# Two steps less lag between the stages of a mixture-of-experts software pipeline

**Profile.** The page is one execution under the profiler, slowest core; times in us unless marked ns, Lnnn a source line. Parts: engine busy times, 40 slices in busy tenths (PEclk is TensorE's granted clock), DMA queues, the critical chain, the costliest instruction groups (busy, mean ns, idle before and its releaser), DMA issues. The chain is left out here.

```text
span 1213.3 us, 33822 instructions
## 1 busy us (share of the span) xinstructions
PE 1068.4 (88%) x11683; PEld 733.6 (60%) x11683; DVE 879.7 (73%) x2948; ACT 818.5 (67%) x2658; POOL 661.1 (54%) x1070
## 2 busy tenths in 40 slices
PE   6699994799999998798899999997996778799996
PEld 4467673377777776465577777775663577654442
DVE  4799997588888886374788888885547312079998
ACT  3688883588888887323888988884327403178886
POOL 1578995788888886111888888882106300002222
PEclk9899997799999998989999999998997899899998
DMA  7000000112222121311112111111001486600000
GB/s 232 2 2 11 11 2 1 27 45 55 57 52 54 45 46 45 117 32 34 41 44 47 45 44 45 45 45 27 1 1 44 92 194 137 142 5 16 16 18 18
DMA packets 69566, 58.79 MB, mean 48 GB/s; under 512 B 42262, under 2 KB 53442, under 8 KB 69122
## 3 DMA queue, kind: packets, MB, share of 16 engines
q1 hardware_dynamic: 69411, 56.83, 19.3%
HBM read 29.40 MB, written 2.38 MB: 26 GB/s over the span
## 5 line engine op out<-in xcount | busy, mean ns | idle before, releaser
L1168 PE MATMUL psum<-wa_wqkv,wa_hT 128*128 128x512 f32 x384 | 189.8, 603 | 4.4 <-DVE wa_tmp L1032 3.2
L1124 ACT ACTIVATE wa_p<-psum,wa_nb 128x128 f32<-128x128 f32 x512 | 183.7, 398 | 4.3 <-DVE wa_nb L1048 4.2
L1048 DVE CUSTOM_DVE_ANT_0 psum<-psum,wa_bias 128x128 f32<-128x128 f32 x512 | 133.0, 323 | 51.2 <-PE psum L1197 51.2
L1014 POOL TENSOR_TENSOR wa_p<-wa_p,wa_rrs 128x512 f32<-128x512 f32 x128 | 133.2, 1040 | 47.7 <-DVE wa_rrs L1057 47.7
L1594 POOL TENSOR_TENSOR ex_total<-ex_total,mod 128x128 f32<-128x128 f32 x32 | 15.5, 485 | 218.3 <-DVE ex_total L1722 218.3
L1124 ACT ACTIVATION_READ_ACCUMULATOR wa_p<-psum,wa_nb 128x1 f32 x512 | 122.2, 239 | 0.0
L1840 PE MATMUL psum<-ex_wc,ex_hT 128*128 128x512 f32 x256 | 117.6, 602 | 3.4 <-DVE ex_yw L1705 2.2
L1769 ACT ACTIVATE ex_yw<-psum,ex_w 128x128 f32<-128x128 f32 x384 | 106.7, 400 | 20.1 <-DVE ex_w L1698 7.4
L985 POOL TENSOR_TENSOR wa_qr<-wa_qr,wa_tmp 128x512 f32<-128x512 f32 x64 | 81.8, 1278 | 64.3 <-DVE wa_tmp L1032 64.3
L1134 ACT ACTIVATE wa_pT<-psum 128x512 f32<-128x512 f32 x128 | 76.6, 598 | 39.7 <-PE psum L1177 39.7
L1381 ACT ACTIVATE ml_gelu<-psum,ml_b 128x512 f32<-128x512 f32 (+1 forms) x48 | 32.9, 685 | 85.0 <-PE psum L1408 71.6
(11 more groups left out here) (256 smaller groups left out, 2978.2 us busy)
## 6 DMA issues: line engine op xcount, KB each, us to landing
wa_vm<-wa_v SPq DMA_DIRECT2D x127, 128.0 KB, 2.3
cv_toep<-cv_zpad SPq DMA_DIRECT2D x32, 256.0 KB, 4.5
cv_toep<-cv_zpad SPq DMA_DIRECT2D x16, 512.0 KB, 6.9
wa_tabs<-in_rotations_dram SPq DMA_DIRECT2D x2, 2048.0 KB, 8.2
wa_rows<-y_rows SPq DMA_DIRECT2D x31, 128.0 KB
wa_rows<-y_rows SPq DMA_DIRECT2D x31, 127.0 KB
x_rows<-in_L_attn_x_dram SPq DMA_DIRECT2D x4, 512.0 KB, 6.0
out_dram<-x_rows SPq DMA_DIRECT2D x32, 64.0 KB, 1.5
```

What stands on the lines that cost most here:

```text
L1014: nc.gpsimd.tensor_tensor(p, p, cols_bc(rrs[:, t % 2, r, :], P), ALU.mult)\
L1048: m = nc.vector.tensor_tensor_reduce(out=s, in0=s, in1=edges, scale=-1.0, scalar=MAX_FLOAT, op0=ALU.add, op1=ALU.min, accum_out=nb[:, t % ...
L1124: e = nc.scalar.activation(pr[:, t % 2, r, h, :], sim_bank[r][:, P * h:P * h + P], ACT.Exp, bias=nb[:, t % 2, r, h:h + 1], scale=-1.0, acc ...
L1168: nc.tensor.matmul(bank, hT[:, t % 3, :], wqkv[:, INNER * k:INNER * k + INNER], start=True, stop=True).then_inc(done.sem, 1)
```

**Timings so far.**

| | before |
|---|---|
| median of 3 runs | 1215.1 us (1211.1 to 1217.58) |
| the profiled execution | 1215.1 us, its span 1213.3 us |
| TensorE busy | 1068.4 us (88%) |
| VectorE busy | 879.7 us (73%) |
| ScalarE busy | 818.5 us (67%) |
| GpSimd busy | 661.1 us (54%) |
| up matmuls (L1840) | 117.6 us, 603 ns each |
| relu on ScalarE (L1769) | 106.7 us |
| halving sums (L1722) | 78.4 us |

**Reference program.**

```python
def _L1_ffn_ref(tokens, gate_w, expert_w, expert_b):
    logits = jnp.einsum('bsh,eh->bse', tokens, gate_w)
    weights = jax.nn.softmax(logits, axis=-1)
    top2_w, top2_idx = jax.lax.top_k(weights, 2)
    flat = tokens.reshape(b * s, h)
    flat_w = top2_w.reshape(b * s, 2)
    flat_idx = top2_idx.reshape(b * s, 2)
    y = jax.nn.relu(jnp.einsum('nh,edh->ned', flat, expert_w) + expert_b[None, :, :])
    sel = jnp.take_along_axis(y, flat_idx[:, :, None], axis=1)
    out = jnp.sum(sel * flat_w[:, :, None], axis=1)
...
h = _layernorm(x, axis=-1) * (1 + ca) + sa
x = x + ga * _L1_attn_ref(h, ...)          # a causal convolution with softmax weights
h = _layernorm(x, axis=-1) * (1 + cb) + sb
x = x + gb * _L1_ffn_ref(h, ...)
```

**Patch.** Every stage from the turn to the residual runs earlier by one to two steps against the normalization. Counted from the step of a group's first relu (UP_LAG), the gate (PE), the top values, the exponential and the weights stay where they are; the turn and the copy of `hT` (`columns`) move from five steps ahead of it to four, and `columns` moves behind the second halving in VectorE's list; the normalization moves from ten steps ahead to eight. In the seam EARLY goes from 6 to 4, and the total number of steps from 44 to 42, so that the first relu stays in the first step behind the convolution's last residual.

```diff
--- before.py
+++ after.py
@@ -1495,7 +1495,7 @@
     GT = 4
     PER_BANK = NE // 4
     ROUNDS_BEFORE = 10
-    UP_LAG = 2 * GT + 2
+    UP_LAG = 2 * GT
     sb = c.sb(ctx)
     w_in = sb("ex_w_in", [P, NE, E])
     wT, wc = sb("ex_wT", [P, NE * E]), sb("ex_wc", [P, B, NE * E])
@@ -1724,9 +1724,9 @@
 
             half = [(halve(k), UP_LAG + 1) for k in range(4)]
             of = lambda f, lag: (by_group(f), lag)
-            return Phase([(relu, UP_LAG), of(z_sum, 6), of(numbers_equal, 5), half[0], of(columns, 2), of(top_values, 4),
-                          of(reciprocal, 6), of(either, 5), of(masked, 6), half[1], of(indices, 4), of(weights, 6),
-                          half[2], of(below_top, 4), of(floats, 4), half[3]], 0, TILES, between)
+            return Phase([(relu, UP_LAG), of(z_sum, 4), of(numbers_equal, 3), half[0], of(top_values, 2),
+                          of(reciprocal, 4), of(either, 3), of(masked, 4), half[1], of(columns, 1), of(indices, 2),
+                          of(weights, 4), half[2], of(below_top, 2), of(floats, 2), half[3]], 0, TILES, between)
 
     class Scalar:
 
@@ -1771,7 +1771,7 @@
                     m.then_inc(relu_done[k].sem, 1)
                 return f
 
-            return Phase([(relu(1), UP_LAG), (by_group(gate_exp), 5), (relu(2), UP_LAG), (normalize, 0),
+            return Phase([(relu(1), UP_LAG), (by_group(gate_exp), 3), (relu(2), UP_LAG), (normalize, 0),
                           (relu(3), UP_LAG)], 0, TILES, between)
 
     class Tensor:
@@ -1841,7 +1841,7 @@
                                      wc[:, batch(t), chunk(k)], start=True, stop=True).then_inc(p_up[k].sem, 1)
                 return f
 
-            return Phase([(by_group(gate), 4), (up(0), UP_LAG), (up(1), UP_LAG), (by_group(turn), 2),
+            return Phase([(by_group(gate), 2), (up(0), UP_LAG), (up(1), UP_LAG), (by_group(turn), 1),
                           (up(2), UP_LAG), (up(3), UP_LAG)], 0, TILES)
 
     return Sync, Gpsimd, Vector, Scalar, Tensor
@@ -1855,7 +1855,7 @@
     QUADS = CH // (SIDES * SIDES)
     STEPS = B * QUADS
     BLOCKS = T // HALF
-    EARLY, EX_STEPS = 6, TILES + 12
+    EARLY, EX_STEPS = 4, TILES + 10
     SET_BEFORE, SET_ROUNDS = 10, 14
     GT = 4
     PARTS = ((0, 8), (8, 16), (16, BLOCKS))
@@ -2064,10 +2064,10 @@
                             on_vector.statistics(dve, g, residual_done)
                         for g in range(PER_B):
                             on_vector.shift(dve, g)
-                later = {9: lambda: on_vector.add_bias(dve, 1)}
+                later = {7: lambda: on_vector.add_bias(dve, 1)}
                 for k, g in enumerate(range(PER_B, GROUPS)):
-                    later[11 + 2 * k] = lambda g=g: on_vector.statistics(dve, g, residual_done)
-                    later[12 + 2 * k] = lambda g=g: on_vector.shift(dve, g)
+                    later[9 + 2 * k] = lambda g=g: on_vector.statistics(dve, g, residual_done)
+                    later[10 + 2 * k] = lambda g=g: on_vector.shift(dve, g)
                 phase = on_vector.phase(dve, later)
                 for step in range(EARLY):
                     phase.step(step)
@@ -2264,7 +2264,7 @@
                     on_scalar.take(act, r)
                 on_scalar.constants_ready(act)
                 act.sem_inc(a_conv, 1)
-                later = {12 + 2 * k: lambda g=g: on_scalar.scale(act, g) for k, g in enumerate(range(PER_B, GROUPS))}
+                later = {10 + 2 * k: lambda g=g: on_scalar.scale(act, g) for k, g in enumerate(range(PER_B, GROUPS))}
                 phase = on_scalar.phase(act, later)
                 for s in range(STEPS):
                     for half in range(2):
```

**Predicted.** VectorE was taken to set the expert loop's pace. Five groups idling about 1.25 us each (6.3 us), less 0.4 us given back, made +5.9 us: 1221.0 us, range 1214.5 to 1227.0.

**Effect.** New time over old: 1.0114, so slower.

The changed kernel takes 1226.57 us (1223.68 to 1230.69), the one before 1215.36 us (1211.1 to 1217.58); both medians of four runs. The ratio of 1.0114, with a 95% interval of 1.0075 to 1.0154, is taken over all eight runs of the changed kernel, whose median is 1229 us. So it is slower, by 11 us or, with all eight, by 14 us; that is clear of the noise, though under 2%. The profiled execution shown here has a span of 1229.6 us.

What follows compares the result with a forecast made beforehand.

Steps and rivals of the forecast that it cites:

- the price of the wait: Expert loop, from copy's end: 0.06 us to gate, 0.91 to first up matmul, 0.44 + 0.60 for its records, 2.01 in all.
- the number of groups that pay: Expert loop: groups 3 to 7 pay, 6.3 us; statistics of about 1.3 us cover groups 1 and 2.
- The sum of +5.9 us: Whole kernel: 6.3 us of VectorE idling in groups 3 to 7, with 0.4 us given back before the first relu.
- The mechanism: Expert loop: VectorE's next relu needs its up product behind late copy and gate, so VectorE idles about 1.25 us per group.
- The 1.25 us forecast for a group: VectorE's idle time per group in the loop: 2.01 us from copy to relu, 0.76 of it VectorE's own work.
- The gain in the seam, 0.4 us: Before the first relu: second group's turn (0.66 us, partly overlapped) and copy leave; copy returns in the loop, 0.4 us counted.
- The rival: Loop: ScalarE's and VectorE's waits absorb late gates, leaving about 1 us of earlier start, 1214 us; same 0.46, faster 0.08.

**Why the prediction was right in its way and short in its size.**

The main cause of the 11 us is that VectorE's copy of the turned rows (`ex_hT`) came too late in its step. With that copy moved from behind the second halving sum to right behind the relu, and every other part of the change kept, the kernel took 1214.3 us beside 1215.3 us before; with only turn and copy moved late in the kernel before, it took 1228.3 us, like the whole change (1226.6 and 1227.2 us in two sets of runs).

- **The step that failed is the price of the wait.** The sum took TensorE's matmuls behind the late copy at the full clock, and so put the cost of a clock that falls at nothing. In the profiled executions it was 3.5 and 8.7 us. A smaller miss is the number of groups that pay, six in place of five. The sum of +5.9 us was about half of the measured +11 to +14 us. That the median of four runs, 1226.6 us, lies just inside the range, which ended at 1227.0, is luck: the median of all eight runs is 1229 us.
- **The mechanism was right.** The prediction said that gate, up matmul and relu would now follow the copy in a row, and that VectorE, which sets the loop's pace, would idle for it. The profile has it: in a steady stretch VectorE did the same work for each group, and groups at full clock lay 17.39 us apart where they had been 16.29 apart. The 1.25 us forecast for a group were 1.10, or 1.34 against the 16.05 us of the kernel with the early copy. In one such group VectorE's next relu came 2.22 us behind the copy and waited 1.55 us for its up product; forecast were 2.01 and 1.25.
- **The number of groups was short by one.** The prediction counted five groups and took the statistics, about 1.3 us on VectorE, to cover groups 1 and 2. Neither group was covered. Group 1's relu waited 0.99 us, with the early copy too (more on this below, with the seam). In group 2, with TensorE's waits filled so that the clock stayed full, the relu still waited 0.36 us, and ScalarE, served late, then let VectorE wait 0.78 us for the scale of the next statistics. It cost 1.27 us, like the rest. Six groups, 2 to 7, make 7.6 us: from the second group's gate to the end, the kernel with filled waits took 141.9 us and the one with the early copy 134.3 us. Beside the kernel before, from VectorE's fifth relu to the end, it is 126.6 against 119.3 us: 7.3 us, 1.2 for each of six groups.
- **The term that was missing is TensorE's clock.** The sum priced gate and up at 0.91 and 1.04 us, the rates of a TensorE at 2.4 GHz. It did not ask what TensorE does in the new wait. It idles 1.3 to 3.1 us ahead of each gate from group 2 on, and in three of the six groups of one execution the granted clock in the 3 us behind that idle time was 0.50 to 0.52, the 1.2 GHz level; in a fourth it was 0.77 and fell only behind the gate's own matmuls. In one group behind such a wait the gate's records took 1.89 us in place of 1.07, VectorE's next wait was 3.31 us in place of 1.55, and the group 20.0 us in place of 17.4. Group 2 took 21.7 us in place of the 19.0 us that it took with filled waits. In one profiled execution the loop held 8.7 us of this, in another 3.5 us. With TensorE's wait filled by three matmuls that nobody reads, the clock stayed at 1.00 through the loop and the kernel took 1224.0 us; with two of them 1223.7 us, where the changed kernel beside it took 1227.2 us. The filling with three is not free: it puts VectorE's fifth relu 35.8 us behind the first turn of the convolution's output in place of 34.5, ahead of the waits that it fills, so the medians show less of the clock's cost than the stretches do.
- The Trainium skill, in "TensorE: Matmul & The Clock Gate", Part 1, puts it as "the default state is throttled, and activity releases the throttle", and says of the rise to the full clock that its point differs from run to run. This case's traces agree with the first: in the loops of all kernels here the clock stayed at 1.00 from every gate that TensorE reached with 1.74 us of idle time or less up to its next wait. They show the second for the fall instead of the rise: behind the same wait of 2.06 us the clock was 0.50 in one execution and 1.00 in another.
- **The gain in the seam, 0.4 us, came and was spent.** With turn and copy gone from the stretch ahead of it, ScalarE's first relu started 0.87 us sooner behind the convolution (17.16 us in place of 18.03 from the first turn of its output). VectorE's residual addition in that stretch came 0.40 us sooner with the turn no longer ahead of its matmuls, and the weights no longer stood behind the copy. The first up matmul gained nothing, 14.63 us in place of 14.64, since TensorE waited for ScalarE's copy of the convolution's output instead. Then the copy came back behind VectorE's first relu, the next relu waited 0.99 us for its up product, and by the fifth relu 0.08 us was left.
- **The rival**, that waits of ScalarE and VectorE would absorb the late gates and leave 1214 us, did not happen: VectorE was busy 15.7 of the 16.3 us of a group and had next to no idle time to absorb anything. That time was reached only when the copy came early again (1214.3 us).

In sum, forecast were +5.9 us: +6.3 for five groups, and 0.4 back. Measured are 7.3 us of order at full clock for six groups (7.6 beside the kernel with the early copy), 0.1 us back, and 3.5 to 8.7 us of clock in the profiled executions: 11 to 16 us, where the medians show +11 to +14.

What stays open: the kernel with only VectorE's copy late, and TensorE's turn where it was, took 1233.9 us, 6 us more than with both late; its loop is no longer than the others', and the rest wasn't told apart from the convolution's spread. How much of the spread of the timed runs is the loop's clock and how much the convolution's is open too.

**What to carry to other kernels.**

Where the engines of a software pipeline run their lists in order, count a stage's distance in instructions of the producing engine down to its consumer, not in steps: the same copy in the same step cost 12 us behind two sums and nothing behind the relu. When a change makes TensorE wait for something once in a loop, price its matmuls behind the wait at the lower clock as well, as an upper end of the range, even if the engine catches up on paper. And where times of one kernel spread, look at the granted clock of the stretch in question, not only at the mean of the whole run: of 9.2 us between two executions of the changed kernel, 4.0 lay ahead of the loop.

**What the runs showed of the hardware that was not expected.**

A TensorE that was busy 15.3 of 17.4 us still dropped to the half level behind a single wait of 2.06 us; others did so behind 2.2 and 3.1 us, and once behind 1.80 us, where two filling matmuls had shortened the wait. The same wait of 2.06 us did so in one execution and not in two groups of another (2.06 and 2.05 us) of the same kernel, which took 5.2 us less for its loop. And idle time bred less idle time: a group slowed by the clock left TensorE late, so its next wait was only 1.28 us and the following group ran at 1.00 again.
